# Two transformer layers with cross attention: the order of the work in each MLP's first weight group

## The edit

In the first weight group VectorE's order becomes

```diff
+        late = pf_[:, 0:2 * HALF * D].rearrange("p (r t n) -> p r t n", r=2, t=HALF)
+        raws = [[nt, gf] + [ahead_[(q - 1) % 3] for q in range(2, 2 * B)] for _ in LAYERS]
+        raws[1][2:4] = [late[:, 0, :, :], late[:, 1, :, :]]
...
+        acc_loaded = [sem(f"acc_loaded{b}") for b in range(B)]
...
                     sums(H - 1)
+                    if last:
+                        wait_apart(sp, (p_lo, at(0, b, BSTEP - LO_POOL, BSTEP - LO_POOL)),
+                                   (p_lo_pool, at(0, b, LO_POOL, LO_POOL)))
+                        for q in (2, 3):
+                            tokens_ahead(LAYERS[1], q)
...
-                    for q in (2, 3):
-                        sp.wait_ge(pb_full, at(0, B - 1, USES, use1("O3", True) + 1))
-                        tokens_ahead(L, q)
...
+                else:
+                    tokens_ahead(L, 4)
+                    tokens_ahead(L, 5)
+                    onto(0)
+                    onto(3)
+                    tokens_ahead(L, 6)
+                    sp.wait_ge(normed, applied(L, 3) + ONE)
+                    onto(1)
+                    onto(2)
+                    sp.wait_ge(normed, applied(L, 4) + ONE)
+                    tokens_ahead(L, 7)
...
                     gelu(0)
+                    gelu(1)
                     if ahead:
                         sqrt_mlp(L, b + 1)
-                    gelu(1)
...
+                    gelu(0)
                     if ahead:
                         norm_stats(L, b + 1)
-                    gelu(0)
+                    gelu(1)
                     if ahead:
                         norm_inverse(L, b + 1)
                         norm_apply(L, 2 * b + 2)
-                    gelu(1)
+                    if g == 0 and b:
+                        onto_bias(range(HALF))
                     gelu(2)
...
                     if g == 0:
-                        dve.wait_ge(acc_loaded, 16 * B * (L.index + 1) + ONE)
-                        ...
+                        onto_bias(range(HALF if b else 0, TT))
```

More of the change, by code:

```diff
@@ L304, in program @@
         ahead_ = [t.bitcast(F32).rearrange("p (t n) -> p t n", t=HALF) for t in ahead_]
-        raws = [nt, gf] + [ahead_[(q - 1) % 3] for q in range(2, 2 * B)]
+        late = pf_[:, 0:2 * HALF * D].rearrange("p (r t n) -> p r t n", r=2, t=HALF)
+        raws = [[nt, gf] + [ahead_[(q - 1) % 3] for q in range(2, 2 * B)] for _ in LAYERS]
+        raws[1][2:4] = [late[:, 0, :, :], late[:, 1, :, :]]
         halves = [nt, gf] + (2 * B - 2) * [nt]
@@ L357, in program @@
         w_ready = sem("w_ready")
-        acc_loaded = sem("acc_loaded")
+        acc_loaded = [sem(f"acc_loaded{b}") for b in range(B)]
         nt_loaded = [sem(f"nt_loaded{i}") for i in range(4)]
@@ L481, in tokens_ahead @@
             def tokens_ahead(L, q):
-                sp.dma_start(raws[q], tokens((x1, x2)[L.index])[:, q // 2, (q % 2) * HALF:(q % 2 + 1) * HALF, :])\
+                sp.dma_start(raws[L.index][q], tokens((x1, x2)[L.index])[:, q // 2, (q % 2) * HALF:(q % 2 + 1) * HALF, :])\
                     .then_inc(nt_loaded[q % 4], 16)
@@ L648, in onto @@
                     sp.dma_start(acc_[:, b * TT * D:(b + 1) * TT * D].rearrange("p (t d) -> p t d", d=D),
[L649 to L658, removed]
+                                 left[:, b, :, :]).then_inc(acc_loaded[b], 16)
+                if L.index == 0:
+                    onto(0)
+                    onto(1)
+                    for q in range(4, 2 * B):
+                        if q > 4:
+                            sp.wait_ge(normed, applied(L, q - 3) + ONE)
+                        tokens_ahead(L, q)
+                        if q == 5:
+                            onto(2)
[3 more added lines that the diff above has]
+                    tokens_ahead(L, 5)
+                    onto(0)
+                    onto(3)
+                    tokens_ahead(L, 6)
+                    sp.wait_ge(normed, applied(L, 3) + ONE)
+                    onto(1)
+                    onto(2)
+                    sp.wait_ge(normed, applied(L, 4) + ONE)
+                    tokens_ahead(L, 7)
                 for b in range(B):
@@ L1231, in norm_stats @@
                     for t in range(HALF):
-                        op = dve.bn_stats(stats[:, HALF * h + t, :], raws[q][:, t, :])
+                        op = dve.bn_stats(stats[:, HALF * h + t, :], raws[L.index][q][:, t, :])
                 op.then_inc(normed, 1)
@@ L1256, in norm_apply @@
                     i = HALF * (q % 2) + t
-                    dst, src = halves[q][:, t, :], raws[q][:, t, :]
+                    dst, src = halves[q][:, t, :], raws[L.index][q][:, t, :]
                     if L.index == 0:
@@ L1636, in gelu, with onto_bias @@
                         split_lo(gs[:, 1, i, :], gf[:, i % 2, :], gs[:, 0, i, :], g_lo)
+                    def onto_bias(ts):
+                        dve.wait_ge(acc_loaded[b], 16 * (L.index + 1) + ONE)
+                        dve.wait_ge(brow_loaded, 16 * (2 * L.index + 2) + ONE)
+                        for t in ts:
+                            a = acc_[:, ds(b * (TT * D) + t * D, D)]
+                            dve.tensor_tensor(a, a, brow[:, :], ALU.add).then_inc(biased, 1)
+                    gelu(0)
                     if ahead:
                         norm_stats(L, b + 1)
-                    gelu(0)
+                    gelu(1)
                     if ahead:
```

## What the kernel has to compute

```
x = L0(x, ctx)        # x (4, 512, 512), ctx (4, 64, 512)
x = L1(ctx, x)        # the second layer's 512 queries per batch are x
L0: h = attn(LN(x), ctx) + x;           y = h + gelu(LN(h) @ fc_w + fc_b) @ proj_w + proj_b
L1: h = attn(x, [ctx; x]) @ out_w + x;  y = x + gelu(rms(h) * post_w @ mlp_w1 + mlp_b1) @ mlp_w2 + mlp_b2
```

## Baseline

| | |
|---|---|
| time, median of 3 runs | 1831.68 us (1827.63 to 1835.1) |
| the profiled execution, time | 1841.25 us |
| the profiled execution, span first to last instruction | 1839.4 us |
| busy: TensorE, VectorE, ScalarE, GpSimd | 89%, 55%, 38%, 29% of the span |
| mean granted TensorE clock | 0.93 |
| first weight group of the first MLP | 318.9 to about 431 us |
| first weight group of the second MLP | 1444.9 to about 1563 us |

### Profiler output for the unedited kernel

How to read it: one execution, slowest core, us unless ns; L and a number is a source line. 1 busy time by engine, 2 the same in 40 slices (tenths; PEclk the granted TensorE clock), 3 DMA queues, 4 the chain that set the end, 5 groups by cost and what they waited for, 6 DMA issues and landing times.

```text
span 1839.4 us, 23103 instructions
## 1 busy us (share of the span) xinstructions
PE 1642.5 (89%) x6993; PEld 1228.5 (67%) x6993; DVE 1010.6 (55%) x1612; ACT 700.5 (38%) x1260; POOL 542.0 (29%) x543
## 2 busy tenths in 40 slices
PE   5778887899999998889988999899987789999998
PEld 4667775667878886556655666666643567787886
DVE  4665565654343335577757856784877364334333
ACT  3433333431111111367557746673776232111111
POOL 2232245404040414134423423351366310404000
PEclk9788898999999998799989999898986799999999
DMA  5012023501010224323222323222221500101011
GB/s 179 1 41 64 23 86 104 182 1 46 0 46 0 80 83 150 94 82 108 79 70 90 104 62 102 84 94 71 84 71 41 206 30 0 46 1 45 0 45 46
DMA packets 60731, 126.13 MB, mean 69 GB/s; under 512 B 10398, under 2 KB 10723, under 8 KB 60643
## 3 DMA queue, kind: packets, MB, share of 16 engines
q1 hardware_dynamic: 53602, 102.08, 17.1%
q0 software_dynamic: 7040, 23.07, 4.2%
HBM read 90.25 MB, written 34.60 MB: 68 GB/s over the span
## 4 chain that ended last, share of the span: by engine, by line
PE 70%; DVE 14%; issue 7%; ACT 4%; DMA 2%; POOL 1%; SPq 1%; DVEq 0%; ACTq 0%; POOLq 0%
PE bank L2067 19%; PE bank L2055 17%; PE bank L1929 5%; DVE RA L1271 4%; PE bank L1925 3%; PE bank L2026 3%; DVE FA L1504 3%; PE bank L1979 3%; PE bank L1964 3%; PE bank L1980 2%; PE bank L1942 2%; PE bank L1727 2%; PE bank L1946 2%; PE bank L1751 2%; PE bank L1802 1%
## 5 line engine op out<-in xcount | busy, mean ns | idle before, releaser
L2067 PE MATMUL bank<-W,RA 128*128 128x512 f32 x1536 | 387.3, 405 | 23.7 <-DVE RA L1271 23.6
L2055 PE MATMUL bank<-RA,W 128*128 (+1 forms) x1536 | 375.5, 396 | 2.7 <-issue 2.3
L2067 PEld LDWEIGHTS bank<-W,RA 128*128 128x128 f32 x1536 | 292.0, 192 | 98.1 <-DVE RA L1271 29.1
L2055 PEld LDWEIGHTS bank<-RA,W 128*128 128x128 f32 x1536 | 288.2, 188 | 75.3 <-issue 6.0
L844 POOL TENSOR_TENSOR RA<-FA,RA 128x512 fp32r<-128x512 f32 (+1 forms) x160 | 215.1, 1348 | 404.3 <-ACT FA L1107 404.1
L1163 ACT ACTIVATE FA<-bank,cols 128x512 f32<-128x512 f32 x128 | 88.1, 688 | 563.1 <-PE bank L2055 563.0
L1271 DVE TENSOR_TENSOR RA<-FA,RA 128x512 fp32r<-128x512 f32 (+2 forms) x308 | 272.6, 887 | 45.7 <-ACT FA L1107 32.0
L1634 DVE CAST RA<-FA 128x512 fp32r<-128x512 f32 x128 | 63.7, 498 | 369.6 <-ACT FA L1163 369.4
L1106 ACT ACTIVATE RA<-bank 128x512 fp32r<-128x512 f32 (+1 forms) x320 | 193.4, 604 | 150.1 <-PE bank L1964 145.9
L1504 DVE TENSOR_REDUCE FA<-bank 128x1 f32<-128x512 f32 x256 | 169.0, 685 | 61.8 <-PE bank L1942 60.6
L1107 ACT ACTIVATE FA<-bank 128x512 f32<-128x512 f32 (+1 forms) x320 | 193.1, 603 | 0.0
(11 more groups left out here) (149 smaller groups left out, 1842.2 us busy)
## 6 DMA issues: line engine op xcount, KB each, us to landing
RA<-k_parts SPq DMA_DIRECT2D x96, 144.0 KB
FA<-after_layer SPq DMA_DIRECT2D x12, 1024.0 KB, 6.2
RA<-q_parts SPq DMA_DIRECT2D x96, 128.0 KB
k_parts<-FA SPq DMA_DIRECT2D x16, 576.0 KB, 2.9
after_att<-FA SPq DMA_DIRECT2D x32, 256.0 KB, 2.1
q_parts<-FA SPq DMA_DIRECT2D x16, 512.0 KB, 2.7
raw<-in_L_xattn_mlp_w_dram POOLq DMA_DIRECT2D x32, 256.0 KB, 3.4
RA<-after_att SPq DMA_DIRECT2D x12, 512.0 KB, 8.1
```

The lines of the kernel that those rows point to most:

```text
L2055: op = pe.matmul(bank[FC1_BANK[i]][:, :], W[:, slot, a, k, i * P:(i + 1) * P], yT_[:, ds(b * (2 * KT * S) + (d * KT + k) * S, S)], start=( ...
L2067: op = pe.matmul(bank[4 + t][:, :], gs[:, a, i, t * P:(t + 1) * P], W[:, slot + 1, d, i, :], start=(i == 0 and a == 0 and d == 0), stop=(i ...
```

## A guess before measuring

TensorE holes ahead of fc2(0) in each first group's first three batches, from VectorE's order, were the loss; gains 7.0 + 2.5 + 5.1 - 0.5 + 3.4 + 4.3 = 21.8 us off 1831.68 give 1809.9, range 1803 to 1818.

## Timing with the edit

New time over old: 0.990, so faster.

The changed kernel takes 1815.93 us (median of 8 runs, 1807.52 to 1818.94) against 1833.06 us (8 runs): a ratio of 0.990, interval 0.9882 to 0.9918, so 15 to 22 us faster. The forecast was 1809.9 us in a range of 1803 to 1818, a gain of 21.8; the measured gain is 17.1.

What follows compares the result with a forecast made beforehand.

Steps and rivals of the forecast that it cites:

- likeliest case: Whole kernel: holes shrink as costed, gain 18 to 25 us, giving 1807 to 1814 us; forecast's chance 0.70.
- Rival (1): TensorE's clock still falls behind small holes: gain 12 to 17, 1815 to 1820 us; chance 0.20 together with longer-chain rival.
- rival (2): VectorE/ScalarE chain longer, root behind gelu(1): 1.3 us in five batches, 6.4 us, 1816; chance 0.20 together with clock rival.
- The costing at T: First three batches per MLP: gains at first transposes 7.0, 2.5, 5.1 and -0.5, 3.4, 4.3, sum 21.8 us.
- From T on the instructions and their covers are the same before and after, save two bias additions: Behind the first transposes in each batch: additions costed at nothing, cover possibly failing by a us in all.
- The collision of batch 0's bias in the second MLP with GpSimd: Batch 0's four bias additions would run beside GpSimd's last unit, costing batch 1 up to 2.05 us; gain taken 2.5.
- a sign of being wrong: Granted clock 0.50 outside first MLP's batch 1, VectorE waiting for an accumulator, or another stage changing over 3 us.
- The other rule: ScalarE table loads: a drain of about 1.38 us each would lengthen the chain 1.4 us in five batches, gain about 15.
- Rivals (3) and (4): Gain given back elsewhere, 1823 to 1832 us, chance 0.07; VectorE waiting for late accumulators, 1832 and more, chance 0.03.
- The "no change" rival: Gain made, but the rest, moved against the clock's own course, gives it back: 1823 to 1832 us, chance 0.07.
- Batch 0 of the first MLP: Statistics come behind gelu(0) instead of in a gap: loss 0 to 1.1 us, 0.5 taken.

Runs made afterwards that it cites:

- number 2: Kernel before with gelu(0) ahead of the statistics and gelu(1) ahead of the root, no early load, no bias spread; median 1819.6 us, ratio 0.992.
- number 10: Changed kernel with only GpSimd's start on the second weight group held back to the middle of batch 2; median 1811.2 us, ratio 0.9882.
- number 4: Changed kernel plus a one-column gelu activation directly behind the root, loading gelu's table early; median 1809.3 us.
- number 6: Changed kernel with the early gelu table load, plus two of four bias additions early in the first MLP's batch 0; median 1812.4 us.
- number 5: Changed kernel with the early gelu table load, plus statistics ahead of gelu(0) again in the first MLP's batch 0; median 1811.7 us.
- 1: Changed kernel's loads and accumulator semaphores alone, with the kernel before's ScalarE and VectorE order and bias at the end; median 1825.1 us, ratio 0.9957.
- 3: Kernel before with two of four bias additions of batches 1 to 3 moved behind the first scaling; median 1829.1 us, ratio 0.9979.
- number 7: Changed kernel with GpSimd's start on the second weight group held back to the end of batch 1; median 1821.8 us.

## Looking back

### Why the prediction was right or wrong

The time lay in the range and the stage sums were near: 4.7 where 7.2 was forecast, 13.6 where 14.6 was. The range was also kind. A gain of 17.1 us by the medians, 18.3 by the stages, is at the lower end of the 18 to 25 of the likeliest case, and 1815.9 us lies outside its 1807 to 1814 and where rivals (1) and (2) were priced, 1815 to 1820 and 1816; it is inside the full range by the 4 us allowed for the spread of the runs. Point by point, T being the first transposes' start within their batch:

- **The costing at T held.** Gains at T, forecast and found: second MLP 7.0 and 6.4 (20.8 to 14.5 us), 2.5 and 4.2, 5.1 and 5.3; first MLP -0.5 and -1.1, 3.4 and 3.3, 4.3 and 4.4. In all 21.8 and 22.5; the sum is closer than its terms, since 1.7 us forecast too little in one batch stands against 0.6 us too much in each of two others. The chain statistics, root, inverse, scaling, taken whole from the old trace, was the right unit: from the start of VectorE's gelu(0) to T the forecast has 8.0 us in the second MLP and 7.5 in the first, and where GpSimd was not beside it the changed kernel took 7.8 (1462.90 to 1470.65) and 7.5 (354.19 to 361.66, first MLP, batch 1). The hole ahead of that last batch's `fc2(0)` was 2.39 us where 1.85 was forecast: the four additions beside GpSimd took 5.09 us there and not 4.54.
- **The step that failed** is "From T on the instructions and their covers are the same before and after, save two bias additions". From T to the batch's end all six batches got longer, 4.3 us in all, where I had allowed 1 us for the bias additions; some 1.3 of the 4.3 is the product at 1.2 GHz. For the rest the cover of gelu's table load had gone: with gelu(1) moved ahead of the root, the load fell behind the wait for `fc1(2)`. Closing those holes gave 5.3 us with the same bias additions, and number 2 has the holes without them. I had asked in rival (2) whether the change of tables makes the way to T longer, and not what it does behind T.
- **The collision of batch 0's bias in the second MLP with GpSimd** (up to 2.05 us, the 2.5 taken) didn't happen: the four additions took 2.49 us, where I had named over 3 us as a sign of being right. They fell between two of GpSimd's units, which stood waiting for their load. VectorE's timeline of the changed kernel, and then GpSimd's:

```profile
1458.10 2.49 DVE L1661 TENSOR_TENSOR FA<-FA,brow 128x512 f32<-128x512 f32 x4
1460.51 2.47 DVE L1687 TENSOR_TENSOR FA<-bank,FA 128x512 f32<-128x512 f32 x4
```

```profile
1460.22 0.85 POOL L717 TENSOR_SCALAR W<-raw 128x512 fp32r<-128x512 f32 x1 [1.99 <-DMA raw<-in_L_xattn_mlp_w_dram]
```

The gain at T of batch 1 was mis-sized by 1.7 us, and that was luck in the time's favour: it made up for part of what was lost behind T. That GpSimd slows VectorE is real, 6.3 us over both stages by number 10.

- **Rival (1), the clock still falls,** came true once in the changed kernel, behind the 1.96 us hole: 4.51 us for a product, 1.5 us lost. The window there has a granted clock of 0.50:

```profile
1444.00:1446.00 2.00, 2.00 (x6) 1.52 (x6) 1.21 (x2) 1.41 (x3) 1.92 (x2) 0.50 1.06 392
```

I had named such a window as a sign of being wrong, and by that sign the claim that the clock stays was wrong in this batch. In the first MLP's batch 1, where I had feared the fall, it did not come. A fall isn't tied to transposes behind the hole: the one in number 4 stood ahead of a plain product. The Trainium skill, "TensorE: Matmul & The Clock Gate", "Part 4: PE-mode transpose", says that transposes do not count as activity for the clock in the way products do, and I had taken from it that holes ahead of transposes cost more. The rows do not decide it: 2.30 us ahead of transposes kept the clock (number 6), 2.08 us ahead of a product lost it once (number 4) and kept it once (number 5). My sentence that the old trace shows no stall directly ahead of transposes was also wrong: the earlier trace rows have one of 0.61 us.

- **The other rule** of the Trainium skill, a drain of about 1.38 us at each change of tables ("ScalarE: Activation LUTs", "What ACT_TABLE_LOAD costs"), does not show: in number 4 the next load starts 0.02 us behind the root and the function 0.01 us behind the load, and T came when the chain without a drain said.
- **Rivals (3) and (4)** did not come. VectorE never waited for an accumulator in the changed kernel. The "no change" rival named the right size of scatter: 11 us in one pair of profiles. A change of over 3 us in another stage was also one of my signs of being wrong; it came, and it is scatter, as the twelve profiles show.
- **Batch 0 of the first MLP** lost 1.1 us at T as bounded. The order has a part in that: T comes at 12.5 to 12.8 us in the four profiles with the old order there and GpSimd beside it (before, 1, 3, 5), at 13.2 to 13.6 in the four with the new one (changed, 2, 4, 6). But the batch does not get shorter by it once the table is early: with the old order back it took the same 27.3 us. Without GpSimd beside it and with both edits it took 26.3.
- **Open:** why the changed kernel's 2.39 us hole left the clock at 2.4 GHz and number 4's of 2.08 us did not, when number 5's of 2.08 us in the same place did.

### What to carry to other kernels

When an instruction is moved ahead of another on its engine, look at what the engine does implicitly between them: here the change of function tables was attached to its next user, and moved behind that user's wait. A one-column activation of the right function pinned it in idle time. And where two engines slow each other, move the one with time to spare to a stage in which nobody waits for the other (number 10); moved to another stage that does wait (number 7), the same microseconds came back.

### What the runs showed of the hardware

- Beside GpSimd's splits, VectorE's elementwise work from and to SBUF took 2.4 to 3.5 times its length at worst (a split 0.69 to 1.67 us, two scalings 0.88 to 2.35, a copy 0.43 to 1.50, all in number 7), while its statistics kept their 2.46 us (number 7) and its sums out of the banks took 2.47 us beside two of GpSimd's instructions (the changed kernel's second MLP, at 1460.51) where they take 2.48 without.
- A hole of some 2 us on TensorE may or may not be followed by a stretch at 1.2 GHz that costs another 1.5 us: holes of 1.45, 1.90, 2.30 and 2.39 us were not, those of 1.96 and 2.66 us were, and one of 2.08 us in the same place was in number 4 and was not in number 5.
- ScalarE loaded gelu's table only when the wait of the gelu behind it was over (1.91 us idle, then 1.28 us of load), not in the idle time ahead of it.
- A stretch of 670 us that the change hardly touches varied by 11 us between two profiles, with a granted clock of 0.91 and 0.93. Here single executions don't measure a change of one per cent; stages cut out of a profile do, to about 1 us (79.2, 80.0 and 79.9 us for one stage in three profiles).
